# A gap of 64 bytes behind each partition's row in DRAM: rows of 12608 bytes in place of 12544

## The chip, the cores and the metric

The kernel runs on all 8 cores of one Trainium2 chip. Each core works on its own 4 of the 32 images and the cores exchange nothing. The metric is the device time of one execution in microseconds, taken on the slowest core. The time before is the median of three runs, 157.97 us.

## The reference

A ShuffleNet-like block on `x` of 32 x 56 x 56 pixels and 512 channels, in fp32. With `bn` written out as a scale and a bias, it computes

```python
h = group_conv1x1(x, w1, b1)               # 8 groups, 512 -> 128 channels
h = relu(bn1(h))
h = channel_shuffle(h, 8)
h = bn3(bn2(depthwise3x3(h, dw_w, dw_b)))  # 128 channels, SAME padding
h = bn4(group_conv1x1(h, w2, b2))          # 8 groups, 128 -> 512 channels
return relu(x + h)
```

## The kernel before

A core's 4 images are cut into 18 chunks of image rows: 14 whole chunks of 14 rows (784 pixels) and 4 half chunks of 7 rows (392 pixels), which are the first two and the last two. The host lays `x` out chunk by chunk. Within a chunk it stands by partition: each of the 128 partitions holds 4 blocks of channels (`KC = 4`) by the chunk's pixels, in one contiguous piece, called a row here. A row of a whole chunk is 4 x 784 x 4 = 12544 bytes, one of a half chunk 6272 bytes. The rows of a chunk follow each other in DRAM without a gap, and so do the chunks. The output has the same layout, and the host turns it back.

All of a core's input stays on chip: `x_sb` holds the 18 chunks side by side, and results are written over the input in place. The function `dram` gives a chunk's place in DRAM as 128 rows, and `on_chip` its place in `x_sb`; `load` and `store` (L222 and L227) copy the one to the other, a single DMA for all 128 partitions.

The order of the transfers is that of SyncE's program. It issues the constants, then the 18 loads, with at most `OUTSTANDING = 3` in flight (load `c` waits for load `c - 3`), then the stores in the order of the chunks, also with three chunks in flight. A store waits besides for `out_ready`, that is for ScalarE's last ReLU of that chunk (L334). For the chunks 9 to 14 the store is cut in two by `store_parts`: channel blocks 0 and 1, then 2 and 3. Each of the two takes half of every partition's row, 6272 bytes, and the second begins 6272 bytes into the row.

The computation, per chunk: TensorE does the first grouped convolution (L455) from `x_sb` into PSUM; ScalarE makes `r_sb` of it (L307); VectorE, with ScalarE for some centres (L318), does the nine taps of the depthwise convolution from `r_sb` into `s_sb` (L392, L404); ScalarE seeds PSUM with `x` plus a bias (L328); TensorE adds the second convolution (L468); ScalarE writes the ReLU back over `x_sb` (L334). The order of the chunks' turns is set by the table `LEADS`.

Of the kernel before, what the change touches and what calls it, by code (L numbers as in the profile page):

```python
# [5 lines left out]
FP32 = mybir.dt.float32  # L6
# [5 lines left out]
P = 128  # L12
IMAGES, H, W, C = 32, 56, 56, 512
CORE_IMAGES = IMAGES // CORES
GROUPS = 8
B = C // 4
KC = C // P
# [19 lines left out]
N_CHUNKS = len(CHUNKS)  # L37

PAIRS = 4
SEEDS_AHEAD = 2  # L40
OUTSTANDING = 3

LEADS = [9, 5, 4, 3, 3, 4, 4, 4, 5, 4, 4, 5, 4, 4, 4, 4, 4, 4]
R_BEFORE = [1, 3]
# [18 lines left out]
def pixels(c):  # L63

    return (CHUNKS[c][2] - CHUNKS[c][1]) * W


def first_pixel(c):
    return CHUNKS[c][0] * H * W + CHUNKS[c][1] * W


def place(c):
    return KC * first_pixel(c)
# [47 lines left out]
def store_parts(c):  # L121

    return [(0, KC // 2), (KC // 2, KC)] if N_CHUNKS // 2 <= c < N_CHUNKS - 3 else [(0, KC)]


def build(nc, x, consts, out):
    ctx = ExitStack()
    with ctx:
# [52 lines left out]
        block = ctx.enter_context(nc.Block())  # L181

        def dram(buf, c, lo=0, hi=KC):

            whole = buf[first_pixel(c) * C:(first_pixel(c) + pixels(c)) * C].rearrange("(p f) -> p f", p=P)
            return whole[:, lo * pixels(c):hi * pixels(c)]

        def on_chip(c, lo=0, hi=KC):
# [30 lines left out]
        @block.sync  # L219
        def _(sp):  # L220
            def load(c):
                sp.dma_start(on_chip(c), dram(x, c)).then_inc(loaded[c], 16)  # L222

            def store(c):
                for lo, hi in store_parts(c):
                    sp.wait_ge(out_ready, c * KC + hi)
                    sp.dma_start(dram(out, c, lo, hi), on_chip(c, lo, hi)).then_inc(stored[c], 16)  # L227

            sp.dma_start(const_sb[:, :], consts).then_inc(consts_in, 16)  # L229
            for c in range(N_CHUNKS):  # L230
                if c >= OUTSTANDING:
                    sp.wait_ge(loaded[c - OUTSTANDING], 16)
                if c == N_CHUNKS - 1:
                    sp.wait_ge(w2_ready, 1)
                load(c)
            for c in range(N_CHUNKS):
                if c <= OUTSTANDING:
                    sp.wait_ge(loaded[N_CHUNKS - 1 - OUTSTANDING + c], 16)
                else:
                    sp.wait_ge(stored[c - OUTSTANDING], 16 * len(store_parts(c - OUTSTANDING)))  # L240
                store(c)
            for c in range(N_CHUNKS):
                sp.wait_ge(stored[c], 16 * len(store_parts(c)))
# [292 lines left out]
```

## Time and profile before

| | us |
|---|---|
| median of three runs | 157.97 (157.57 to 158.44) |
| the profiled execution | 158.89 |
| its span on the slowest core (core 0) | 157.2 |
| spans of the eight cores | 155.3 to 157.2 |

| of the span, core 0 | busy |
|---|---|
| DMA queue of the program | 96.5% of 16 engines |
| VectorE | 83% |
| ScalarE | 82% |
| TensorE | 81% |

The span runs from the first to the last instruction of the program on a core; the execution's time is 1.7 us longer than the longest span. The DMA share is the mean over the core's 16 DMA engines. Rates in GB/s count what these engines moved for this core alone; each of the eight cores moves as much at the same time.

### The profile page before, as it was taken

Reading aid. Unit: us, or ns where it says so; the run is one execution under the profiler, and the core shown is the slowest. Engines: PE = TensorE matmul, PEld = TensorE weight load, DVE = VectorE, ACT = ScalarE, POOL = GpSimd, SP = SyncE. Lnnn points to the kernel's source line nnn. Section 1 sums busy time; section 2 is a strip of 40 time slices with the busy share of each in tenths; the row PEclk is TensorE's granted clock in tenths of the full one; section 3 lists DMA queues with packets and bytes.
Section 4 is the critical chain, followed back from the end, with each engine's and each line's share of the span. In section 5 each row is a group of like instructions: output and inputs, shape, how many; then the busy total and the mean of one; then the engine's idle time right before and its main releaser. Section 6 shows DMA issues by size and latency. Waiting matters only on the chain.

```text
span 157.2 us, 1703 instructions; the slowest of 8 cores (155.3 to 157.2 us)
## 1 busy us (share of the span) xinstructions
PE 127.8 (81%) x528; PEld 53.8 (34%) x528; DVE 129.8 (83%) x168; ACT 128.7 (82%) x176; POOL 8.3 (5%) x30
## 2 busy tenths in 40 slices
PE   6251877999999999999999998999986958999200
PEld 2000342334434434344444343435342434543000
DVE  0539579999999999999999999999999999991000
ACT  3014188999999999999999999999998989999300
POOL 4285000000000000000000000000000000000000
PEclk9999999999999999999999999999999999999955
DMA  5899999999999999999999999999999999999991
GB/s 82 233 313 335 322 342 332 345 343 335 331 344 329 345 348 343 332 335 335 342 393 418 329 355 348 361 345 347 348 337 334 355 342 356 348 356 367 346 330 53
DMA packets 6200, 51.60 MB, mean 328 GB/s; under 512 B 688, under 2 KB 816, under 8 KB 3376
## 3 DMA queue, kind: packets, MB, share of 16 engines
q1 hardware_dynamic: 6192, 51.50, 96.5%
q8 instruction: 4, 0.07, 0.2%
q14 instruction: 4, 0.03, 0.1%
HBM read 25.81 MB, written 25.69 MB: 328 GB/s over the span
## 4 chain that ended last, share of the span: by engine, by line
DVE 57%; issue 16%; DMA 9%; PE 6%; ACT 4%; SPq 1%; DVEq 0%
DVE s_sb L404 55%; DMA x_sb<-x 9%; PE ps L468 4%; DVE s_sb L392 2%; PE ps L455 2%; ACT x_sb L334 2%; ACT ps L328 1%; ACT s_sb L318 1%; ACT r_sb L307 1%; SPq L222 1%; SPq L229 0%; DVEq L411 0%
## 5 line engine op out<-in xcount | busy, mean ns | idle before, releaser
L404 DVE SCALAR_TENSOR_TENSOR s_sb<-r_sb,const_sb,s_sb 128x770 f32<-128x770 f32 (+7 forms) x144 | 123.3, 921 | 4.4 <-ACT r_sb L307 2.1
L468 PE MATMUL ps<-s_sb,w_sb 128*128 128x392 f32 x256 | 96.7, 512 | 8.8 <-DVE s_sb L404 5.1
L468 PEld LDWEIGHTS ps<-s_sb,w_sb 128*128 128x128 f32 x256 | 44.4, 189 | 61.2 <-ACT ps L328 22.8
L328 ACT ACTIVATE ps<-x_sb,work_sb 128x784 f32<-128x784 f32 (+1 forms) x72 | 64.9, 902 | 0.0
L334 ACT ACTIVATE x_sb<-ps 128x784 f32<-128x784 f32 (+1 forms) x72 | 55.7, 803 | 2.2 <-PE ps L468 2.1
L455 PE MATMUL ps<-x_sb,const_sb 128*32 128x392 f32 x256 | 27.5, 544 | 8.4 <-DMA x_sb<-x 8.4
L307 ACT ACTIVATE r_sb<-ps,work_sb 128x784 f32<-128x784 f32 (+1 forms) x18 | 17.6, 977 | 13.6 <-PE ps L455 13.5
L455 PEld LDWEIGHTS ps<-x_sb,const_sb 128*32 128x32 f32 x256 | 6.8, 114 | 26.5 <-issue 17.7
L318 ACT ACTIVATE s_sb<-r_sb,work_sb,const_sb 128x784 f32<-128x784 f32 (+1 forms) x11 | 11.4, 1037 | 0.1
L392 DVE TENSOR_SCALAR s_sb<-r_sb,const_sb,work_sb 128x784 f32<-128x784 f32 (+1 forms) x7 | 4.4, 632 | 3.8 <-ACT r_sb L307 3.8
L475 PE MATMUL ps<-s_sb 1*128 1x512 bf16 x8 | 3.6, 626 | 1.4 <-POOL s_sb L258 1.4
L286 POOL TENSOR_SCALAR x_sb<-x_sb,work_sb 128x128 f32<-128x128 f32 x4 | 3.0, 772 | 0.1
L364 DVE TENSOR_SCALAR sq_in<-const_sb 128x7 f32<-128x7 f32 x1 | 0.2, 170 | 3.3 <-DMA const_sb<-consts 3.3
L445 PEld LDWEIGHTS ps<-x_sb 128*128 128x128 f32 x8 | 1.6, 304 | 1.3 <-issue 1.3
L475 PEld LDWEIGHTS ps<-s_sb 1*128 1x128 bf16 x8 | 1.0, 135 | 3.0 <-issue 1.7
L294 ACT ACT_TABLE_LOAD x1 | 1.3, 1283 | 0.8 <-PEq L522 0.8
L445 PE MATMUL ps<-x_sb 128*128 128x128 f32 x8 | 1.8, 399 | 0.0
L283 POOL COPY x_sb<-const_sb 64x16 f32<-64x16 f32 x8 | 1.6, 194 | 0.5
L294 ACT ACTIVATE sq_out<-sq_in 128x7 f32<-128x7 f32 x1 | 0.2, 208 | 1.5 <-DVE sq_in L364 1.5
L298 ACT COPY w_sb<-ps 128x512 f32<-128x512 f32 x1 | 0.6, 562 | 0.0
L258 POOL MEMSET s_sb<- 1x512 bf16 x1 | 0.5, 514 | 0.3 <-POOLq L522 0.3
L289 POOL TENSOR_TENSOR work_sb<-work_sb,const_sb 128x4 f32<-128x4 f32 x1 | 0.5, 517 | 0.1
(28 smaller groups left out, 5.9 us busy)
## 6 DMA issues: line engine op xcount, KB each, us to landing
x_sb<-x SPq DMA_DIRECT2D x14, 1568.0 KB, 14.2
out<-x_sb SPq DMA_DIRECT2D x16, 784.0 KB, 10.9
out<-x_sb SPq DMA_DIRECT2D x8, 1568.0 KB, 14.0
x_sb<-x SPq DMA_DIRECT2D x4, 784.0 KB, 9.1
const_sb<-consts SPq DMA_DIRECT2D x1, 117.5 KB, 2.5
```

The costliest lines, as they stand in the source:

```text
L283: nc.gpsimd.tensor_copy(dst[:, :, at:at + 2], w2_dense[half, k]).then_inc(tables, 1)
L286: nc.gpsimd.tensor_scalar(diagonal[:, k], ident, scale4[:, k:k + 1], None, ALU.mult)\
L307: nc.scalar.activation(by_bank(r_rows(lo, hi)), pair(t), ACT.Relu, bias=bias1, scale=scale1).then_inc(r_ready, 1)
L318: nc.scalar.activation(s_rows(lo, hi), r_rows(lo, hi), ACT.Identity, bias=beta, scale=tap_column(0, 0)).then_inc(centred_act, 1)
L328: nc.scalar.activation(pair(t), by_bank(on_chip(c, k, k + 1)), ACT.Identity, bias=bias4[:, k:k + 1]).then_inc(seeded, 1)
L334: nc.scalar.activation(by_bank(on_chip(c, k, k + 1)), pair(t), ACT.Relu).then_inc(out_ready, 1)
L392: nc.vector.tensor_scalar(s_rows(lo, hi), r_rows(lo, hi), tap_column(0, 0), beta, ALU.mult, ALU.add).then_inc(centred_dve, 1)
L404: nc.vector.scalar_tensor_tensor(dst, rows(r_rows(lo + dr, hi + dr), dc), tap_column(dr, dc), dst, ALU.mult, ALU.add).then_inc(done, 1)
L445: last = nc.tensor.matmul(ps[:, 2 * (t % PAIRS), k * P:(k + 1) * P], w2_wide[:, k * P:(k + 1) * P], diagonal[:, k], start=(k == 0), stop=T ...
L455: last = nc.tensor.matmul(bank(t, h)[2 * MID * k:2 * MID * (k + 1)], w1_sb[:, k], x_sb[:, at:at + HALF], start=True, stop=True)
L468: last = nc.tensor.matmul(bank(t, h), w2_sb[:, k * P:(k + 1) * P], s_rows(top, top + HALF_ROWS), start=False, stop=True, skip_group_check= ...
L475: nc.tensor.matmul(ps[:, b], zeros[0:1, 0:P], zeros[:, :], start=True, stop=True).then_inc(banks_open, 1)
```

## The change

Each row in DRAM is followed by 64 bytes (`ROW_GAP = 16` floats) that are neither read nor written by the device. A whole chunk's row then begins 12608 bytes after the one before it, a half chunk's row 6336 bytes. What the DMAs move, and where it lies on the chip, stays. The host fills the gapped layout of `x` and leaves the gaps out when it reads the output.

```diff
+ROW_GAP = 16
...
+def row_in_dram(c):
+    return KC * pixels(c) + ROW_GAP
+
+
+def block_in_dram(c):
+    at = P * sum(map(row_in_dram, range(c)))
+    return slice(at, at + P * row_in_dram(c))
...
         def dram(buf, c, lo=0, hi=KC):
 
-            whole = buf[first_pixel(c) * C:(first_pixel(c) + pixels(c)) * C].rearrange("(p f) -> p f", p=P)
+            whole = buf[block_in_dram(c)].rearrange("(p f) -> p f", p=P)
             return whole[:, lo * pixels(c):hi * pixels(c)]
...
-    out = nc.dram_tensor("out", (CORE_IMAGES * H * W * C,), FP32, kind="ExternalOutput").ap()
+    out = nc.dram_tensor("out", (block_in_dram(N_CHUNKS - 1).stop,), FP32, kind="ExternalOutput").ap()
```

No instruction is added, removed or moved on any engine. The 43 DMAs stand in the same order, with the same 128 partitions and the same elements per partition; the DRAM side's step from partition to partition grows from 3136 to 3152 floats (1568 to 1584 in half chunks).

## Rows read from the trace of the kernel before

**Rows 1.** The page's first lines: the span, and each engine's busy time.
```profile
span 157.2 us, 1703 instructions; the slowest of 8 cores (155.3 to 157.2 us)
...
PE 127.8 (81%) x528; PEld 53.8 (34%) x528; DVE 129.8 (83%) x168; ACT 128.7 (82%) x176; POOL 8.3 (5%) x30
```

**Rows 2.** The page's DMA rows: 40 slices, packets, the program's queue, bytes.
```profile
DMA  5899999999999999999999999999999999999991
GB/s 82 233 313 335 322 342 332 345 343 335 331 344 329 345 348 343 332 335 335 342 393 418 329 355 348 361 345 347 348 337 334 355 342 356 348 356 367 346 330 53
DMA packets 6200, 51.60 MB, mean 328 GB/s; under 512 B 688, under 2 KB 816, under 8 KB 3376
...
q1 hardware_dynamic: 6192, 51.50, 96.5%
...
HBM read 25.81 MB, written 25.69 MB: 328 GB/s over the span
```

**Rows 3.** SyncE's own waits over the whole span: us, times, longest.
```profile
SPq L222 <- DMA x_sb<-x: 65.8, 15, 5.1
SPq L227 <- DMA out<-x_sb: 45.6, 12, 4.8
SPq L226 <- ACT x_sb L334: 12.2, 4, 5.3
SPq L227 <- DMA x_sb<-x: 7.2, 3, 3.7
SPq L243 <- DMA out<-x_sb: 7.2, 3, 3.5
```

**Rows 4.** Issues of L222 (loads) and L227 (stores): first and last start, us.
```profile
L222 SPq DMA_DIRECT2D x_sb<-x x18: 327/328/432, 1.2 to 73.3; - x18
...
L227 SPq DMA_DIRECT2D out<-x_sb x24: 332/332/454, 73.7 to 148.7; - x24
```

**Rows 5.** Core 0 by stretches: engines' busy us, PE clock, DMA share, GB/s.
```profile
73.00:84.00 11.00, 10.93 (x42) 4.83 (x42) 10.86 (x13) 10.92 (x15) 0.00 (x0) 1.00 0.99 369
...
20.00:72.00 52.00, 48.70 (x233) 19.75 (x236) 51.06 (x57) 50.55 (x71) 0.00 (x0) 1.00 1.00 338
88.00:108.00 20.00, 19.16 (x89) 7.95 (x88) 19.79 (x22) 20.00 (x27) 0.00 (x0) 1.00 1.01 348
122.00:134.00 12.00, 9.27 (x29) 4.82 (x27) 11.96 (x15) 11.28 (x16) 0.00 (x0) 1.00 1.01 350
...
108.00:122.00 14.00, 12.08 (x47) 5.46 (x46) 13.72 (x17) 13.34 (x19) 0.00 (x0) 1.00 1.00 342
```

**Rows 6.** Cores 2 and 7, the same two stretches of stores, columns as before.
```profile
88.00:108.00 20.00, 19.15 (x88) 7.93 (x88) 19.79 (x23) 20.00 (x26) 0.00 (x0) 1.00 1.01 347
122.00:134.00 12.00, 9.27 (x28) 4.83 (x27) 11.96 (x15) 11.29 (x16) 0.00 (x0) 1.00 1.02 352
...
88.00:108.00 20.00, 19.15 (x89) 7.93 (x88) 19.83 (x22) 20.00 (x26) 0.00 (x0) 1.00 1.01 350
122.00:134.00 12.00, 9.27 (x28) 4.89 (x27) 11.93 (x16) 11.30 (x16) 0.00 (x0) 1.00 1.01 350
```

**Rows 7.** The chain that ended last: start us, us, what.
```profile
2.17 13.95 DMA x_sb<-x
...
16.16 2.88 PE ps L455 x16
...
146.40 0.50 ACT x_sb L334
```

**Rows 8.** The last instructions of the program, in order of time.
```profile
146.40 0.50 ACT L334 ACTIVATE x_sb<-ps 128x392 f32<-128x392 f32 x1 [0.22 <-PE ps L468]
148.72 0.33 SPq L227 DMA_DIRECT2D out<-x_sb  x1
```

**Rows 9.** The page's DMA issues: KB each, median us from issue to landing.
```profile
x_sb<-x SPq DMA_DIRECT2D x14, 1568.0 KB, 14.2
out<-x_sb SPq DMA_DIRECT2D x16, 784.0 KB, 10.9
out<-x_sb SPq DMA_DIRECT2D x8, 1568.0 KB, 14.0
```

More of the change, by code:

```diff
@@ L517 @@
     for core in range(CORES):
-        chunks = [x_cores[core, first_pixel(c):first_pixel(c) + pixels(c)].transpose(2, 1, 0).reshape(-1)
-                  for c in range(N_CHUNKS)]
-        in_maps.append({"x": np.concatenate(chunks), "consts": consts})
+        x_in = np.zeros(block_in_dram(N_CHUNKS - 1).stop, np.float32)
+        for c in range(N_CHUNKS):
+            block = x_in[block_in_dram(c)].reshape(P, row_in_dram(c))
+            block[:, :KC * pixels(c)] = \
+                x_cores[core, first_pixel(c):first_pixel(c) + pixels(c)].transpose(2, 1, 0).reshape(P, -1)
+        in_maps.append({"x": x_in, "consts": consts})
     nc = bacc.Bacc("TRN2", target_bir_lowering=False, dynamic_dma_scratch_size=128)
@@ L532 @@
         for c in range(N_CHUNKS):
-            part = flat[first_pixel(c) * C:(first_pixel(c) + pixels(c)) * C]
+            part = flat[block_in_dram(c)].reshape(P, row_in_dram(c))[:, :KC * pixels(c)]
             images[core, first_pixel(c):first_pixel(c) + pixels(c)] = part.reshape(P, KC, pixels(c)).transpose(2, 1, 0)
```

## The prediction

> **What bounds the kernel now.** I began with the page's busy times. No compute engine is over 83% of the span [rows 1], while the program's DMA queue keeps the 16 DMA engines at 96.5%, and from the third of 40 slices to the last but one every digit is a 9 [rows 2]. So the transfers are the first suspect. SyncE's waits confirm it: it waits 65.8 us in all for earlier loads before it may issue the next, 45.6 us for earlier stores, and only 12.2 us for ScalarE's results [rows 3]. The loads are issued from 1.2 to 73.3 us and the stores from 73.7 to 148.7 us [rows 4]: the kernel is a stage that reads, then one that writes, with a short overlap.
>
> The rates by stretch say what the transfers are limited by. While only loads run, the core gets 338 GB/s with its DMA engines busy all the time; while whole-row stores run, 348; and where the last loads and the first stores overlap, 369 [rows 5], with a slice of 418 [rows 2]. The engines can thus move more than they do in either stage, so what holds them back there is the memory's side of the path, or what leads to it, and there the place of a row in DRAM can matter. That is the only thing that the change touches.
>
> Last, the end. The chain of work that ended last runs through the computation: it starts from the first whole chunk's load, 13.95 us long, and leads to ScalarE's ReLU at 146.4 us [rows 7]. That chain ends at 146.9 us, but the last store is issued at 148.72 us [rows 8], so 1.8 us later it is an earlier store's landing that lets it go, and the span ends at 157.2. From 146.9 us on nothing is left but stores that are queued. A DMA that is slower by some us moves the end by as much. One that is faster gives it back nearly whole as long as stores are queued when the ReLU ends. The tail after 146.9 us is 10.3 us long, and the last half chunk's own bytes need 0.80 MB / 348 GB/s = 2.3 us of it, so some 8 us go to stores ahead of it and to the end's fixed part; gains of 2 or 3 us would come through.
>
> **The change part by part.** It removes, adds and moves no instruction, and all covers stay where they are. Three things change in DRAM.
>
> *The bytes moved:* none more. The bytes between rows are skipped. Rows are still one packet each: 18 loads and 24 stores of 128 rows, plus 128 for the constants, are 5504 packets, and 43 DMAs with 16 small ones each are the 688 under 512 bytes; together 6192, the queue's count [rows 2]. I expect 6192 after. Nothing is added to the time by that.
>
> *Where a row starts:* 12544 is 256 x 49, so before, each row of a whole chunk began on a multiple of 256 bytes, if the tensor does. 12608 is 64 x 197: afterwards one row in four does, and the others begin 64, 128 or 192 bytes behind one. For the cost of that the trace has a near row. The stores of chunks 9 to 14 are cut in two, and their second halves begin 6272 = 128 x 49 bytes into the row, off the multiple of 256 by 128. In the stretch where only such stores run (122 to 134 us) the core wrote 350 GB/s, against 348 for whole, fully aligned rows [rows 5]; cores 2 and 7 show 352 against 347 and 350 against 350 [rows 6]. So a ragged start in half of the packets, and twice as many packets, cost nothing that can be seen. For the stores I take 0.
>
> For the loads no steady stretch has ragged rows, so I bound them. Below: 0, as in the stores. Above: as if the gap were read along with each row, 18 x 128 x 64 bytes = 0.147 MB, at 338 GB/s 0.44 us. Both are near, and I take the middle, 0.2 us. The same upper bound for the stores would be 0.147 MB / 348 GB/s = 0.42 us.
>
> The Trainium skill has a rule that speaks against the change (DMA: Bandwidth & Descriptors, section How a descriptor splits into AXI transactions): a descriptor is cut at multiples of 256 bytes, and one that starts between them fetches the bytes below its start too, which are unused and cost time. By that rule the rows would fetch 0, 64, 128 and 192 bytes too much in turn, 96 on average, an estimate of 0.22 MB or 0.65 us for the loads, and the sum would be 0.65 us rather than 0.2; the half-row stores at 350 GB/s do not show such a cost on the writing side, and no row here shows the reading side.
>
> *Which parts of the memory are in use together:* 16 engines work at the same time at places a few rows apart, and the pitch between rows grows by 0.5%. If rows collided in the memory before, they may do so less, or more. The nearest rows for what this could be worth are the two rates: reading that came up to writing would go from 338 to 348 GB/s. The 25.69 MB of x take 76.0 us at 338 and 73.8 us at 348, a gain of 2.2 us. A loss of the same kind is bounded by the slowest stretch of stores, 342 GB/s where whole-row and half-row stores are mixed (108 to 122 us), 1.7% under 348 [rows 5]: over the transfers of both stages, 76.0 us and 73.8 us, 1.7% is 2.6 us. Nothing in the trace favours either sign, and 12544 is an odd multiple of 256, not a large power of two that would line rows up. I take 0.
>
> **The sum:** 0 + 0.2 + 0 = +0.2 us. The profiled execution took 158.89 us with a span of 157.2; it would be 159.1 after. That execution lies 0.9 us above the median of the runs, 157.97, so for the median I predict 158.2 us. The three runs before spread over 0.9 us, so that less than 0.5% (0.8 us) is no change as far as a measurement tells.
>
> **The rivals.**
>
> *Slower: the ragged ends cost in memory.* Half of the rows now start and end on odd multiples of 64 bytes, which no row of before did (12544 and 6272 are both multiples of 128). If the memory writes or reads in blocks of 128 bytes, each such end is a part of a block, shared with the gap, and each costs more than its bytes. The place is both stages, and it decides once an end costs more than 0.5% of the transfer of its row. For it speaks that transfers are on the path in both stages [rows 3], so that nothing hides it; against it, that the ragged halves of the stores cost nothing at 128 bytes. By the bound above: +2.6 us, 160.6.
>
> *Faster: the rows collide less.* For it speaks that reading at 338 is below writing at 348, and that a mixture does better than either [rows 5], so that reading might have something to gain; against it, that the slices of the reading stage, from the fourth on, lie between 322 and 348 [rows 2], without a pattern. By the bound above: -2.2 us, 155.8. The Trainium skill knows such collisions (the same page, Latency and other measured facts) at row pitches of large powers of two, where a padding of 192 bytes did not help and one of 4 KiB did. By that, 64 bytes here would do nothing; no row here shows a pitch of that kind.
>
> *Nothing at all arrives at the end*, as the transfers' small loss hides behind the computation: 158.0. SyncE does wait for ScalarE four times [rows 3]. It can't be told apart from my forecast by the time.
>
> **How the numbers follow.** The chance of no change within 0.5% is 0.58, of which my forecast has most and the hidden case the rest. The slower rival has 0.27, the faster one 0.15. The range takes in both bounds, since each holds more than 0.1: 155.8 to 160.6. The forecast's own range is 157.4 to 158.8, from the bounds of 0 and 0.86 us (the gap moved in both stages) and half of the spread of the runs.
>
> **What would show it.** After the change, the packets should be 6192 and 51.50 MB as before; the reading stretch 20 to 72 us should show 337 to 339 GB/s, whole-row stores 347 to 350, half-row stores 350 to 352. A load of 1568 KB should land 14.2 us after its issue, a store 14.0 [rows 9]. The slower rival would show both stretches under 335 and 344, or the stores alone; the faster one would show over 343 in the reading stretch and the first store issued a us or more earlier than 73.7. I am wrong if odd multiples of 64 bytes behave unlike the 128 that the trace has, or if the number of packets changes.

## The result, and the profile after

The changed kernel took 159.06 us (median of ten runs, 158.46 to 160.15) against 157.95 us for the kernel before (ten runs, 157.43 to 158.49): the ratio is 1.0064, with a 95% interval of 1.0034 to 1.0094. By the ratio that is a loss of 1.0 us; the medians differ by 1.1. The time lies inside the range of the prediction (155.8 to 160.6), but outside the forecast's own range (157.4 to 158.8), and the ratio lies past the 0.5% that were called no change, though its interval reaches back under them. The likeliest case of the prediction, no change, is not what came. Three executions among those of the experiments (160.60, 162.43 and 162.92 us) were in a slower state, more than 1.5% above the fastest of their kernels, and are left out of the ratios and means below.

The profiled execution took 158.87 us with a span of 157.2 on its slowest core, here core 1; that of before had taken 158.89. These two single executions hide the difference, since the one of before lay 0.9 us above its median. The page of the changed kernel, to be held against [rows 1, 2]:

```profile
span 157.2 us, 1703 instructions; the slowest of 8 cores (155.7 to 157.2 us)
...
PE 129.4 (82%) x528; PEld 54.1 (34%) x528; DVE 129.7 (83%) x168; ACT 128.9 (82%) x176; POOL 8.5 (5%) x30
...
DMA  5899999999999999999999999999999999999991
GB/s 74 257 329 303 345 326 332 322 339 342 333 335 316 329 338 346 335 345 332 322 385 433 345 355 354 351 351 350 354 340 340 347 348 357 353 350 367 338 343 70
DMA packets 6200, 51.60 MB, mean 328 GB/s; under 512 B 688, under 2 KB 816, under 8 KB 3376
...
q1 hardware_dynamic: 6192, 51.50, 96.5%
```

Packets and bytes are the same to the last digit, and the DMA engines are as busy as before from the third slice on. No transfer was cut otherwise and none was added.

SyncE's waits, where L232, L236, L237 and L253 are L222, L226, L227 and L243 of before [rows 3], and the issues of the loads (L232) and of the stores (L237), as in [rows 4], here of core 1:

```profile
SPq L232 <- DMA x_sb<-x: 66.6, 15, 5.4
SPq L237 <- DMA out<-x_sb: 44.2, 12, 5.5
SPq L236 <- ACT x_sb L344: 12.6, 4, 5.2
SPq L253 <- DMA out<-x_sb: 6.9, 3, 3.8
SPq L237 <- DMA x_sb<-x: 6.8, 3, 3.5
```

```profile
L232 SPq DMA_DIRECT2D x_sb<-x x18: 327/328/429, 1.2 to 74.1; - x18
...
L237 SPq DMA_DIRECT2D out<-x_sb x24: 332/332/657, 74.5 to 149.0; - x24
```

[Rows 3, 4] are of core 0, and the cores differ by as much as the change does. Core 1 of the kernel before had:

```profile
SPq L222 <- DMA x_sb<-x: 66.5, 15, 4.9
```

```profile
L222 SPq DMA_DIRECT2D x_sb<-x x18: 327/328/429, 1.2 to 74.0; - x18
...
L227 SPq DMA_DIRECT2D out<-x_sb x24: 332/333/473, 74.4 to 147.5; - x24
```

On this core hardly anything moved ahead of the stores: the first store goes out at 74.5 us where it went at 74.4. In the mean of the eight cores it goes out at 74.4 us in place of 74.0, and the waits for loads are 66.5 us in place of 66.1. So these two executions show some 0.4 us of the loss ahead of the stores. The rates by stretch on the cores 0, 2 and 7 (columns as in [rows 5]):

```profile
core 0: us, PE busy (x) PEld busy (x) DVE busy (x) ACT busy (x) POOL busy (x), PEclk, DMA share, GB/s
20.00:72.00 52.00, 49.10 (x221) 19.22 (x220) 50.45 (x56) 48.95 (x69) 0.00 (x0) 1.00 0.99 333
...
88.00:108.00 20.00, 19.41 (x88) 8.02 (x88) 19.79 (x22) 20.00 (x26) 0.00 (x0) 1.00 1.01 348
...
122.00:134.00 12.00, 9.32 (x28) 4.86 (x26) 11.96 (x15) 11.29 (x16) 0.00 (x0) 1.00 1.01 348
...
core 2: us, PE busy (x) PEld busy (x) DVE busy (x) ACT busy (x) POOL busy (x), PEclk, DMA share, GB/s
20.00:72.00 52.00, 47.47 (x232) 19.46 (x236) 51.23 (x57) 50.50 (x70) 0.00 (x0) 1.00 0.99 334
...
88.00:108.00 20.00, 19.19 (x89) 7.92 (x87) 19.79 (x23) 20.00 (x26) 0.00 (x0) 1.00 1.01 348
...
core 7: us, PE busy (x) PEld busy (x) DVE busy (x) ACT busy (x) POOL busy (x), PEclk, DMA share, GB/s
20.00:72.00 52.00, 48.27 (x233) 19.19 (x236) 51.16 (x57) 50.59 (x70) 0.00 (x0) 1.00 0.99 337
...
88.00:108.00 20.00, 19.15 (x89) 7.92 (x88) 19.79 (x22) 20.00 (x27) 0.00 (x0) 1.00 1.01 349
```

Of the kernel before, the reading stretch of cores 2 and 7, which was not shown yet:

```profile
core 2: us, PE busy (x) PEld busy (x) DVE busy (x) ACT busy (x) POOL busy (x), PEclk, DMA share, GB/s
20.00:72.00 52.00, 48.93 (x236) 19.79 (x239) 51.21 (x57) 50.59 (x70) 0.00 (x0) 1.00 1.00 338
...
core 7: us, PE busy (x) PEld busy (x) DVE busy (x) ACT busy (x) POOL busy (x), PEclk, DMA share, GB/s
20.00:72.00 52.00, 48.78 (x237) 19.25 (x236) 51.23 (x57) 50.60 (x70) 0.00 (x0) 1.00 1.00 337
```

The mean of all eight cores in the reading stretch was 337.9 GB/s (337 to 339) before and is 335.1 (333 to 337) after. The whole-row stores had a mean of 348.8 and have 349.0, the half-row stores had 351.4 and have 351.1. So in these two profiles reading is 0.8% slower, an estimate of 0.6 us of its 76, and writing did not change. On the slowest core the end is as it was: ScalarE's last ReLU ends at 147.9 us and the last store is issued 1.1 us later, still behind an earlier store, so that a delay of the transfers reaches the end of the span (before: [rows 8]).

```profile
147.43 0.50 ACT L344 ACTIVATE x_sb<-ps 128x392 f32<-128x392 f32 x1 [0.21 <-PE ps L478]
149.01 0.33 SPq L237 DMA_DIRECT2D out<-x_sb  x1
```

### The profile page after: what moved, and what is told of

It reads as the page before. It is cut to its first block, busy times and chain, and to the rows that moved or that the text cites. A ratio compares the mean times of both kernels' runs of the same rounds, so it can differ in the third digit from the quotient of the medians.

```text
span 157.2 us, 1703 instructions; the slowest of 8 cores (155.7 to 157.2 us)
## 1 busy us (share of the span) xinstructions
PE 129.4 (82%) x528; PEld 54.1 (34%) x528; DVE 129.7 (83%) x168; ACT 128.9 (82%) x176; POOL 8.5 (5%) x30
## 3 DMA queue, kind: packets, MB, share of 16 engines
q1 hardware_dynamic: 6192, 51.50, 96.5%
## 4 chain that ended last, share of the span: by engine, by line
DVE 54%; issue 16%; DMA 9%; PE 8%; ACT 6%; SPq 1%; DVEq 0%
DVE s_sb L414 52%; DMA x_sb<-x 9%; PE ps L478 6%; ACT x_sb L344 2%; DVE s_sb L402 2%; ACT ps L338 2%; PE ps L465 2%; ACT s_sb L328 1%; ACT r_sb L317 1%; SPq L232 1%; SPq L239 0%; DVEq L421 0%
## 5 line engine op out<-in xcount | busy, mean ns | idle before, releaser
L478 PE MATMUL ps<-s_sb,w_sb 128*128 128x392 f32 x256 | 98.7, 520 | 8.5 <-DVE s_sb L414 4.2
L478 PEld LDWEIGHTS ps<-s_sb,w_sb 128*128 128x128 f32 x256 | 45.0, 192 | 62.2 <-ACT ps L338 24.5
```

The lines of the kernel that those rows point to most:

```text
L478: last = nc.tensor.matmul(bank(t, h), w2_sb[:, k * P:(k + 1) * P], s_rows(top, top + HALF_ROWS), start=False, stop=True, skip_group_check= ...
```

## The experiments

What had to be told apart was first which side pays, x or the output, and then what of the new layout it pays for. The theories go by these names in the expectations: *fetch* (a row that starts between two multiples of 256 bytes costs the bytes below its start too, on reading alone), *write* (the stores pay), *pitch* (the distance between rows decides which rows meet in memory), *contiguity* (any gap costs), *size* (the longer tensor is placed otherwise) and *row* (it is the rows' places, not the tensor's length).

Beside the ratio I use a second measure, which is sharper here. Each run lists the span of every core; the slowest of eight varies more than their mean. "Mean span" below is the mean over the eight cores and over the runs of the kernel, less the same of the kernel before on the same chip, with twice its standard error over the runs. "Reading" is the mean over the cores of the GB/s between 20 and 72 us of one profile. The experiments ran on three chips; the kernel before took 157.69, 160.31 and 160.15 us on them, so a time is compared only with times of the same chip.

| x in DRAM (output as before, unless said) | ratio (95% interval) | mean span, us | reading, GB/s |
|---|---|---|---|
| gap of 64 in x | 1.0077 (1.0048 to 1.0107) | +1.00 ± 0.15 | 337.0 |
| gap of 64 in the output alone | 1.0002 (0.9980 to 1.0024) | +0.12 ± 0.15 | 340.5 |
| gap of 256 in both | 1.0047 (1.0022 to 1.0071) | +0.77 ± 0.18 | 337.5 |
| x moved by 192 bytes | 1.0067 (1.0042 to 1.0092) | +0.86 ± 0.13 | 337.1 |
| *second chip:* unchanged | 0.9988 (0.9965 to 1.0011) | -0.03 ± 0.17 | 332.0 |
| gap of 512 in x | 1.0041 (1.0004 to 1.0078) | +0.34 ± 0.21 | 331.8 |
| four pieces per row, aligned | 1.0237 (1.0195 to 1.0279) | +3.88 ± 0.21 | 318.4 |
| four pieces per row, moved by 192 | 1.0257 (1.0207 to 1.0308) | +4.02 ± 0.21 | 318.8 |
| *third chip:* 192 bytes more at the end | 1.0012 (0.9981 to 1.0043) | -0.03 ± 0.18 | 331.9 |
| tensor of 25 MiB | 1.0019 (0.9991 to 1.0047) | +0.24 ± 0.14 | 331.8 |
| gap of 64 in x, in 25 MiB | 1.0062 (1.0034 to 1.0091) | +0.95 ± 0.20 | 330.5 |
| x moved by 4096 bytes | 1.0017 (0.9988 to 1.0047) | +0.03 ± 0.14 | 333.4 |

On the third chip the three layouts that lost little or nothing read 331.8 to 333.4 GB/s. A difference of 2 GB/s between two single profiles says little, therefore, and the times weigh more than this column.

**The gap in x alone, and in the output alone.** The change cut in two:

```diff
-ROW_GAP = 16
+X_GAP, OUT_GAP = 16, 0
...
-            whole = buf[block_in_dram(c)].rearrange("(p f) -> p f", p=P)
+            whole = buf[block_in_dram(c, X_GAP if buf is x else OUT_GAP)].rearrange("(p f) -> p f", p=P)
```

> Gap of 64 bytes in x alone; the output as before the change. Fetch theory (a row that is read from a start between two multiples of 256 bytes costs the bytes below its start too, 96 on average here; writes cost nothing): all of the change's loss, about +0.65 us or 0.4% (the whole change measured +1.0 us), the reading stretch 20 to 72 us at 335 GB/s in the mean of the cores (before: 338), stores at 349. Write theory (odd multiples of 64 bytes cost in the stores): no change, 158.0 us, reading at 338. Pitch theory (rows 64 bytes further apart meet each other differently in memory): a loss too, reading at 335.

The other half has `X_GAP, OUT_GAP = 0, 16`.

> Gap of 64 bytes in the output alone; x as before the change. Fetch theory: no change, 158.0 us (within 0.3%), reading at 338 GB/s, whole-row stores at 349. Write theory: the change's loss, +0.6 to +1.0 us, stores at 345 to 347. Pitch theory: as the fetch theory if it is the reads that meet, else a loss.

The gap in x alone has all of the loss, 1.0077, and the gap in the output none, 1.0002. The reading stretch and the whole-row stores of two cores, first with the gap in x, then with the gap in the output:

```profile
core 0: us, PE busy (x) PEld busy (x) DVE busy (x) ACT busy (x) POOL busy (x), PEclk, DMA share, GB/s
20.00:72.00 52.00, 48.61 (x237) 19.49 (x238) 51.35 (x57) 50.59 (x71) 0.00 (x0) 1.00 1.00 336
88.00:108.00 20.00, 19.15 (x89) 8.11 (x88) 19.82 (x22) 20.00 (x26) 0.00 (x0) 1.00 1.01 350
...
core 2: us, PE busy (x) PEld busy (x) DVE busy (x) ACT busy (x) POOL busy (x), PEclk, DMA share, GB/s
20.00:72.00 52.00, 49.16 (x238) 19.78 (x239) 51.65 (x57) 50.59 (x70) 0.00 (x0) 1.00 1.00 337
88.00:108.00 20.00, 19.14 (x89) 8.23 (x82) 19.83 (x23) 20.00 (x26) 0.00 (x0) 1.00 1.01 350
```

```profile
core 0: us, PE busy (x) PEld busy (x) DVE busy (x) ACT busy (x) POOL busy (x), PEclk, DMA share, GB/s
20.00:72.00 52.00, 49.09 (x221) 19.22 (x220) 50.14 (x55) 48.71 (x68) 0.00 (x0) 1.00 1.00 340
88.00:108.00 20.00, 19.41 (x88) 7.83 (x87) 19.79 (x22) 20.00 (x27) 0.00 (x0) 1.00 1.01 349
...
core 2: us, PE busy (x) PEld busy (x) DVE busy (x) ACT busy (x) POOL busy (x), PEclk, DMA share, GB/s
20.00:72.00 52.00, 49.10 (x238) 19.25 (x236) 51.22 (x57) 50.59 (x71) 0.00 (x0) 1.00 1.00 342
88.00:108.00 20.00, 19.15 (x89) 8.06 (x88) 19.82 (x22) 20.00 (x26) 0.00 (x0) 1.00 1.01 350
```

On these cores the whole-row stores write 349 or 350 GB/s with and without a gap in their rows, and the loads read 4 or 5 GB/s more slowly with one, 3.5 in the mean of the eight cores. The first store goes out at 74.1 us with the gap in x and at 73.0 with the gap in the output, in the same mean: here the loss is made ahead of the stores. The write theory falls. One weakness: no other layout with x unchanged was profiled on this chip, and the kernel before had read 337.9 in its own profile, so that the 340.5 stands alone. That reading pays rests on the times first.

**A larger gap that keeps the rows aligned.** `ROW_GAP = 64`, 256 bytes, in x and the output.

> Gap of 256 bytes in both, so that the pitch changes four times as much (12800 bytes) but every whole row starts on a multiple of 256 bytes, as before the change. Fetch theory: no change, 158.0 us, reading at 338 GB/s. Pitch theory: a change of 0.5% or more, either sign, reading off 338 by 2 GB/s or more.

The loss was 1.0047, +0.77 us, about three quarters of that of the 64 bytes, though whole rows start on multiples of 256 as before. So the fetch theory is not the whole of it. A gap of 256 bytes in the output alone was not run; that the loss is on the reading side rests on the stores' 350.1 GB/s in the mean of the cores, on the first store, which goes out at 74.0 us in that mean (73.0 with the gap in the output alone), and on the 64 bytes in the output, which cost nothing.

**x moved, without a gap.**

```diff
+X_SHIFT = 48
...
+            at = first_pixel(c) * C + (X_SHIFT if buf is x else 0)
+            whole = buf[at:at + pixels(c) * C].rearrange("(p f) -> p f", p=P)
```

> No gap; all of x lies 192 bytes further on, so that each whole row starts 192 bytes behind a multiple of 256, at the pitch of before. Fetch theory: twice the dose, 192 bytes more per row of 12544, 1.5% of the 76 us of reading: +1.2 us, 159.1, reading at 333 GB/s. Pitch theory: no change, 158.0, reading at 338. A theory that counts pieces of 256 bytes per row (50 for 49 in every row, against three rows in four with the gap): 4/3 of the change's loss, about 336 to 334 GB/s.

A loss of 1.0067, +0.86 us, again with the first store at 74.1 us in the mean of the cores. Moving the starts of the rows costs by itself, at the pitch of before. But fetch foresaw 1.2 us here and 0.65 with the gap; measured were 0.86 and 1.00, so that the larger dose cost no more. Counting pieces of 256 bytes does no better: it foresaw a loss 4/3 as large as the gap's.

**No change, a gap of 512 bytes, and smaller pieces** (second chip). The unchanged kernel as a null, that is a run in which nothing is changed; `X_GAP, OUT_GAP = 128, 0`; and x in four pieces per row:

```diff
+PIECE_SHIFT = 0
...
+def piece(c):
+    return -(-pixels(c) // 64) * 64
...
+            if buf is x:
+                return buf[pieces_of(c)].rearrange("(p k f) -> p k f", p=P, k=KC)[:, lo:hi, 0:pixels(c)]
...
-                sp.dma_start(on_chip(c), dram(x, c)).then_inc(loaded[c], 16)
+                sp.dma_start(on_chip(c).rearrange("p (k f) -> p k f", k=KC), dram(x, c)).then_inc(loaded[c], 16)
```

> The kernel before, unchanged, to see what the measurement makes of no change and what reading rate it has on this chip. All theories: ratio 1.000 within 0.3%; the reading stretch 20 to 72 us at 340 GB/s, as in the run with the gap in the output alone, if the 337 of the three others is a loss, or at 337 if it is that run that stands out.

> Gap of 512 bytes in x alone: rows of whole chunks still start on multiples of 256 bytes, the pitch is 13056 = 256 x 51, an odd multiple as before (49), where 256 bytes made an even one (50). Fetch theory: no change, 157.7 us, reading at 340 GB/s. Pitch theory, in the form that an odd multiple spreads the 16 engines' rows well: no change either. Contiguity theory (rows that follow each other without a gap are read better, whatever the gap): the loss of 0.5% as with 256 bytes, reading at 337.5.

> x in DRAM as four pieces per row (one per block of channels, 3136 bytes), each padded to 3328 = 256 x 13 bytes, so that every piece starts on a multiple of 256; four times as many read packets. It is the base for the same with ragged starts. All theories: the packets of the loads grow from 2304 to 9216; by the fixed cost of a packet the time is 158 to 165 us.

The last has `PIECE_SHIFT = 48`.

> The same pieces at the same pitch, all 192 bytes further on, so that every piece starts 192 bytes behind a multiple of 256. Fetch theory: 192 bytes more per 3136, 6.1% of about 76 us of reading, 4 to 5 us slower than the aligned pieces. A theory that counts pieces of 256 bytes (13 per piece in both): no difference. Pitch and contiguity theories: no difference.

The null is 0.9988 and -0.03 us, so neither measure shows a difference where there is none. It read 332 GB/s; this chip is slower, so that the null can't say which of the first chip's rates stands out. The 512 bytes cost 0.34 ± 0.21 us: less than the 256 bytes, which were tried on another chip and stood in the output too, and barely clear of nothing; its one profile shows no slower reading (331.8 against 332.0). It is inconclusive between pitch and contiguity.

The pieces are the sharpest test of fetch, and at its full size it fails. The packet rows, then the reading stretch of cores 0 and 2, for the aligned pieces and for those moved by 192 bytes:

```profile
DMA packets 13112, 51.60 MB, mean 319 GB/s; under 512 B 688, under 2 KB 2864, under 8 KB 12080
...
core 0: us, PE busy (x) PEld busy (x) DVE busy (x) ACT busy (x) POOL busy (x), PEclk, DMA share, GB/s
20.00:72.00 52.00, 47.72 (x235) 19.53 (x237) 51.23 (x57) 50.52 (x70) 0.00 (x0) 1.00 1.01 320
...
core 2: us, PE busy (x) PEld busy (x) DVE busy (x) ACT busy (x) POOL busy (x), PEclk, DMA share, GB/s
20.00:72.00 52.00, 48.95 (x222) 19.50 (x222) 50.28 (x56) 48.98 (x68) 0.00 (x0) 1.00 1.00 319
```

```profile
DMA packets 13112, 51.60 MB, mean 314 GB/s; under 512 B 688, under 2 KB 2864, under 8 KB 12080
...
core 0: us, PE busy (x) PEld busy (x) DVE busy (x) ACT busy (x) POOL busy (x), PEclk, DMA share, GB/s
20.00:72.00 52.00, 47.56 (x228) 19.71 (x231) 51.22 (x57) 50.16 (x69) 0.00 (x0) 1.00 1.01 319
...
core 2: us, PE busy (x) PEld busy (x) DVE busy (x) ACT busy (x) POOL busy (x), PEclk, DMA share, GB/s
20.00:72.00 52.00, 47.42 (x228) 20.03 (x226) 50.55 (x56) 50.25 (x69) 0.00 (x0) 1.00 1.01 321
```

The 6912 more packets are there in both (9216 for 2304). 318.4 and 318.8 GB/s, 164.24 and 164.37 us, 0.14 ± 0.24 us apart in the mean span: no difference that can be seen, where 4 to 5 us were foreseen. (The mean rates of the packet rows, 319 and 314, are of the fastest execution of the one kernel, 163.68 us, and the slowest of the other, 166.10.) If the bytes below each start used up the same reading rate as the others, the moved pieces would have drawn 318.8 x (3136 + 192) / 3136 = 338 GB/s on a chip where the unchanged kernel reads 332. The test has two limits. Aligned pieces of whole chunks end 64 bytes past a multiple of 256, and moved ones end on one, so both have one ragged end and 13 blocks each. And the pieces read more slowly than whole rows to begin with, 318 against 332 GB/s, so that the extra bytes may be hidden in part by whatever holds the pieces back. What is out is that these pieces pay in full for the bytes below a start; a cost per ragged end or per block is not.

**The tensor's length, and a move that keeps the alignment** (third chip). All layouts of x that lost had made the tensor longer too, so its placement was a suspect of its own.

```diff
+X_TAIL = 48
...
-        in_maps.append({"x": np.concatenate(chunks), "consts": consts})
+        in_maps.append({"x": np.concatenate(chunks + [np.zeros(X_TAIL, np.float32)]), "consts": consts})
```

> x as before the change, every row at its old place, but the tensor is 192 bytes longer at its end, as it was in the run with x moved by 192 bytes. Size theory (every x layout that lost so far also made the tensor longer than 49 x 512 KiB, and what lies behind it is placed otherwise): a loss of 0.4 to 0.8%. Row theory (where rows start and how far apart they lie sets the loss): no change within 0.3%.

The same with `X_TAIL = 131072`:

> x as before, every row at its old place, in a tensor of exactly 25 MiB (50 x 512 KiB). Row theory: no change within 0.3%. Size theory: no change if a multiple of 512 KiB is what matters, a loss of 0.4 to 0.8% if any other length does it.

The gap in x alone, with the host's array set to 25 MiB (`x_in = np.zeros(25 << 18, np.float32)`):

> Gap of 64 bytes in x alone, in a tensor of exactly 25 MiB, to be set against the same length without gaps. Row theory: the loss of the gap in x alone again, 0.5 to 1.0% over the kernel before. Size theory: the same time as the 25 MiB tensor without gaps.

And `X_SHIFT = 1024`:

> All of x 4096 bytes further on, without gaps, so that every row keeps its place within blocks of 256 bytes and up to 4096. Theory that starts between multiples of some block up to 4096 bytes cost (the loss with x moved by 192 bytes): no change. Size theory: a loss of 0.4 to 0.8%. Theory that only the old places are good, whatever the move: a loss as well, told from the size theory by the tensor that is only longer.

The longer tensors lost little or nothing (-0.03 and +0.24 us), and the gap lost 0.95 us in 25 MiB, 0.71 ± 0.22 more than the same length without it, so the size theory falls. The profiles of these two show little of that: 330.5 against 331.8 GB/s, and the first store at 75.9 us in the mean of the cores in both, so where in the span this loss is made is not shown. The move by 4096 bytes cost nothing (+0.03 ± 0.14) where that by 192 cost 0.86 ± 0.13, each against the kernel before on its own chip; the two were not run on the same one. That pair is the cleanest result here: pitch, contiguity and bytes are the same in both, and apart from the tensor's length, which cost nothing for 192 bytes, only the place of the rows' starts within blocks of up to 4096 bytes differs.

None of the twelve was faster than the kernel before.

## Why the prediction was right or wrong

**What bounds the kernel: right as far as it was tested.** What the loads lost came through to the end: on the first chip the gap in x let the first store out 1.1 us later than the gap in the output did, and its mean span is 0.9 us longer. Whether the limit lies on the memory's side of the path, as the prediction inferred, or in how the DMA engines handle a row, no run tells apart.

**The bytes and packets: right.** 6192 and 51.50 MB, as before.

**The stores at 0: right for this gap.** In the mean of the cores whole-row stores ran at 349 GB/s and half-row stores at 351 before and after, and the gap in the output alone is at 1.0002.

**The loads at 0.2 us: wrong, and this is the step that failed.** The gap in x alone cost 1.00 ± 0.15 us and, in the 25 MiB tensor, 0.95 ± 0.20. Both are above the bound of 0.44 us that I had set, and far above the middle that I took. The reading stretch, at 335.1 GB/s in the mean of the cores, is below the 337 to 339 that I had named. The bound priced the gap as bytes, as though the worst that a gap can do were to be read; nothing in the trace supported that. And the row that it leaned on, half-row stores at 350 GB/s, was a row of writing, which proved to tell nothing of reading: the same gap that cost 1.00 us in x cost nothing that can be seen in the output (0.12 ± 0.15).

**The ranges: partly luck.** That 159.06 lies within 155.8 to 160.6 is owed to the slower rival's bound, which came from a stretch of mixed stores and has nothing to do with what the loads did. The forecast's own range was added up unevenly: half of the spread, 0.4 us, went off its lower end and was not put on its upper one. With it on both it is 157.5 to 159.3 and takes in 159.06, without making the 0.2 us right.

**Which parts of the memory are in use together, at 0: not confirmed.** Gaps of 256 bytes (in x and the output) and of 512 bytes (in x), which keep the starts of whole rows on the multiples, cost 0.77 ± 0.18 and 0.34 ± 0.21 us. So a gap seems to cost something apart from where the rows start, and part of the 1.0 us may be that. How the loss divides between the starts and the gap is open: neither was measured alone at 64 bytes, and whether the two add is not known.

**The rule of the Trainium skill** on how a descriptor is cut at 256 bytes (DMA: Bandwidth & Descriptors, How a descriptor splits into AXI transactions) gave the right sign on the reading side, and its estimate of 0.65 us was nearer to the loss than my 0.2 (worked out again it is 0.56 us, as every other row of the half chunks began off the multiples of 256 before, too). As a price it does not hold here: estimated by it, x moved by 192 bytes costs 1.2 us against 0.86 measured, the aligned gap of 256 bytes nothing against 0.77, and the moved pieces 4 to 5 us against 0.14 ± 0.24.

**The rivals.** The slower rival had the sign, and 1.0 us came of the 2.6 that it named. Its place was half wrong, since the stores pay nothing. Its mechanism, ends on odd multiples of 64 bytes, is neither shown nor excluded for the reading side. For it, moving by 192 bytes puts both ends of each row there, and moving by 4096 none; and the pieces had one such end in either form. Against it, it would make the move by 192 cost twice what the gap costs, and it cost no more. The faster rival did not come. That the loss hides behind the computation did not come either.

## What to carry to other kernels

A row of writing is no price for reading: where a stage reads at the memory's limit, look for rows of reading with the new starts, and if there are none, widen the bound beyond the bytes. No layout of x that was tried beat long rows without gaps at multiples of 256 bytes from the tensor's start; moving them by 192 bytes or setting them apart by 64 cost 0.9 to 1.0 us, a little over 1% of the reading stage. A loss of half a per cent is seen better in the mean of the cores' spans than in the slowest core's time, and needs a null beside it.

## What the runs showed of the hardware

- Reading was sensitive to a gap of 64 bytes between rows and writing was not: 1.0077 for the gap in x, 1.0002 for the same gap in the output. Other layouts of the output alone were not tried.
- Reading was sensitive to where the rows start at an unchanged pitch: x moved by 192 bytes cost 0.86 ± 0.13 us, by 4096 bytes 0.03 ± 0.14.
- Four small packets per row cost more than ragged rows: whole chunks' rows in four packets of 3136 bytes, each followed by 192 unused ones, read at 318 GB/s, against 332 with one of 12544, and cost 3.88 us. The DMA share of that stretch was 1.00 or 1.01 in both, so it does not show such a loss.
- The chips differ by more than the effect: the same kernel took 157.69 us on one and 160.31 on another, and read 338 GB/s in its first profile and 332 on the second chip of the experiments.
